# A mixture-of-experts phase that scatters its rows instead of gathering them

### What does this kernel compute?

```python
def _L0_ffn_ref(x, router_w, gate_up_w, down_w, shared_gate_w, shared_up_w, shared_down_w):
    ...
    logits = jnp.einsum('btc,ec->bte', x, router_w)
    top_vals, top_idx = jax.lax.top_k(logits, TOP_K)          # 2 of 16 experts
    gates = jax.nn.sigmoid(top_vals)
    ...
    gu = jnp.einsum('nc,ech->neh', xf, gate_up_w)
    gate, up = jnp.split(gu, 2, axis=-1)
    h = jax.nn.silu(gate) * up
    out_all = jnp.einsum('neh,ehc->nec', h, down_w)
    moe = jnp.einsum('ne,nec->nc', w_full, out_all).reshape(Bb, Tt, C)
    ...
    shared = jnp.einsum('bts,cs->btc', jax.nn.silu(sg) * su, shared_down_w)
    return moe + shared
x = x + 0.5 * _L0_ffn_ref(_layernorm(x, axis=-1), ...)
x = x + _L0_attn_ref(_layernorm(x, axis=-1), ...)
x = x + 0.5 * _L0_ffn_ref(_layernorm(x, axis=-1), ...)
```

### Which lines change?

In the third phase the order of the work is turned round. The front gives each expert a region of its own in DRAM (33 blocks of 128 rows). Step by step it computes the place of each choice (a running count is carried from step to step) and scatters the normalised row, with the pair's number in an extra 129th column, straight to its place: 8 indirect DMAs per step. Each region is closed by a blank block of 128 rows. The rank block is gone; a small table, made at the end of the front, tells which block of which expert each of the 79 tiles is. The expert block loads a tile with a plain DMA whose address comes from a register, and scatters the tile's output rows by the pair number that came with them into a table of pairs; rows beyond an expert's list go to spare rows. The last block loads the pairs in token order with plain DMAs and adds them (`PairRows`, as the front does for the layer before). The shared expert's gate and up products move into the front, its down products into the expert block.

```diff
+GROUPS = 2 * BATCH + 1
+ROW = D + 1
+BLOCKS = TILES + 1
...
+def units_at(i):
+    first = 2 * max(i - 2, 0)
+    return first, (2 * (i - 1) if i >= 2 else first)
...
+def front_scatter(nc, core, tag, combine, shared):
+    S = SEQ_TILES
+    ring = 3
+    tiles = 2 * PAIRS
...
+    with Scope(nc, tag) as s, nc.Block(no_gpsimd_drain=True) as block:
+        norm = [s.sb(f"norm{k}", [P, 2, BATCH, ROW]) for k in range(ring)]
...
+        back = PairRows(s, *combine, depth=4)
+        @block.sync
+        def _(sp):
+            for j in range(back.depth):
+                back.load(sp, j)
+            for j in range(back.depth, S):
+                back.load(sp, j)
+            sp.wait_ge(ends_ready, 1)
+            for e in range(FFN_EXPERTS):
+                n = sp.value_load(row_end[0:1, e:e + 1], min_val=0, max_val=(FFN_EXPERTS * BLOCKS - 1) * P)
+                sp.dma_start(core.expert_rows[bass.ds(n, P), :], blank[:]).then_inc(blanked, 16)
+            sp.wait_ge(blanked, 16 * FFN_EXPERTS)
+        @block.gpsimd
+        def _(pool):
+            for i in range(S + 1):
+                if i < S:
+                    pool.wait_ge(stats_ready, i + 1)
+                    if i >= 2:
+                        pool.wait_ge(norm_ready, i - 1)
+                    pool.tensor_tensor(rstd[i % 2][:], var_eps[i % 2][:], core.c("minus_half")[:, 0:BATCH], ALU.pow).then_inc(root_ready, 1)
+                    pool.wait_ge(root_ready, i + 1)
+                    pool.tensor_tensor(offset[i % 2][:], neg_mean[i % 2][:], rstd[i % 2][:], ALU.mult).then_inc(scale_ready, 1)
+                j = i - 1
+                if j >= 0:
+                    pool.wait_ge(copied, j + 1)
+                    pool.wait_ge(slots_ready, j + 1)
+                    for k in range(2):
+                        for b in range(BATCH):
+                            g = k * BATCH + b
+                            pool.indirect_dma_start(
+                                out=core.expert_rows, out_offset=bass.IndirectOffsetOnAxis(ap=slot_int[:, j, g:g + 1], axis=0),
+                                in_=norm[j % ring][:, k, b, :], in_offset=None,
+                            ).then_inc(scattered[j % ring], 16)
+            for k in range(ring):
+                pool.wait_ge(scattered[k], 16 * 2 * BATCH * len(range(k, S, ring)))
+        @block.scalar
+        def _(act):
+            def normalise(j):
+                act.wait_ge(scale_ready, j + 1)
+                if j >= ring:
+                    act.wait_ge(turned, j - ring + 1)
+                    act.wait_ge(scattered[j % ring], 16 * 2 * BATCH * (j // ring))
+                for b in range(BATCH):
+                    last = nc.scalar.activation(norm[j % ring][:, 0, b, 0:D], core.x[:, b, j, :], ACT.Identity,
+                                                bias=offset[j % 2][:, b:b + 1], scale=rstd[j % 2][:, b:b + 1])
+                last.then_inc(norm_ready, 1)
...
+            def second_copy(j):
+                act.wait_ge(norm_ready, j + 1)
+                nc.scalar.activation(norm[j % ring][:, 1, :, 0:D], norm[j % ring][:, 0, :, 0:D], ACT.Copy).then_inc(copied, 1)
...
+            for i in range(S + 2):
+                if i < S:
+                    normalise(i)
+                    copy_turned(i)
+                if 0 <= i - 1 < S:
+                    copy_logits(i - 1)
+                if i < S:
+                    second_copy(i)
+                for n in range(*units_at(i)):
+                    units.keep(nc, act, n, 0)
...
+            def measure(j):
+                xj = core.x[:, :, j, :]
+                back.add(nc, vec, xj, j)
+                for b in range(BATCH):
+                    last = nc.vector.bn_stats(stats[j % 2][:, b, :], xj[:, b, :])
+                link(last)
+                for b in range(BATCH):
+                    last = nc.vector.bn_aggr(mean_var[j % 2][:, b, :], stats[j % 2][:, b, :])
+                link(last)
+                if j >= 2:
+                    vec.wait_ge(scale_ready, j - 1)
+                nc.vector.tensor_scalar(neg_mean[j % 2][:], mean_var[j % 2][:, :, 0], -1.0, None, ALU.mult)
+                nc.vector.tensor_scalar(var_eps[j % 2][:], mean_var[j % 2][:, :, 1], LN_EPS, None, ALU.add).then_inc(stats_ready, 1)
+            def choose(j):
+                mine = picks[j % 2]
+                lead = core.c("lead") if j == 0 else upto[(j - 1) % 2][:, :, GROUPS - 1]
+                nc.vector.tensor_copy(mine[:, :, 0], lead)
+                vec.wait_ge(logits_read, j + 1)
+                top_two(nc, link, logits[:, :, j, :], core.c("rev"),
+                        [mine[:, :, 1 + k * BATCH:1 + (k + 1) * BATCH].rearrange("p e b -> p b e") for k in range(2)],
+                        [core.tops[:, k, :].rearrange("p (b j) -> p b j", b=BATCH)[:, :, j] for k in range(2)],
+                        (same[:], first[:]))
+                flat = lambda ap: ap.rearrange("p e g -> p (e g)")
+                nc.vector.tensor_tensor_scan(flat(upto[j % 2][:]), core.c("restart9"), flat(mine[:]), 0.0, ALU.mult, ALU.add
+                                             ).then_inc(picked, 1)
+            def slots(j):
+                if j >= ring:
+                    vec.wait_ge(scattered[j % ring], 16 * 2 * BATCH * (j // ring))
+                codes = core.c("codes").rearrange("p (k b j) -> p k b j", k=2, b=BATCH)[:, :, :, j]
+                nc.vector.tensor_copy(norm[j % ring][:, :, :, D].bitcast(I32), codes)
+                vec.wait_ge(placed, j + 1)
+                by_group = lambda ap: ap.rearrange("p e g -> p g e")
+                place = place_ps[:, 0:FFN_EXPERTS * 2 * BATCH].rearrange("p (e g) -> p e g", e=FFN_EXPERTS)
+                nc.vector.tensor_tensor(chosen[:], by_group(place), by_group(picks[j % 2][:, :, 1:]), ALU.mult).then_inc(place_read, 1)
+                vec.wait_ge(place_read, j + 1)
+                link(nc.vector.tensor_reduce(slot[:], chosen[:], axis=AX, op=ALU.add))
+                nc.vector.tensor_copy(slot_int[:, j, :], slot[:]).then_inc(slots_ready, 1)
+                vec.wait_ge(slots_ready, j + 1)
+            def table():
...
+                link(nc.vector.tensor_tensor_scan(ends[rows, :], core.c("ones")[rows, :], used[rows, :], 0.0, ALU.mult, ALU.add))
...
+            for i in range(S + 1):
+                if i < S:
+                    measure(i)
+                if i >= 1:
+                    choose(i - 1)
+                    slots(i - 1)
+            nc.vector.sem_inc(tops_ready, 1)
+            table()
+        @block.tensor
+        def _(pe):
...
+            def place(j):
+                pe.wait_ge(picked, j + 1)
+                if j >= 1:
+                    pe.wait_ge(place_read, j)
+                out = place_ps[:, 0:FFN_EXPERTS * 2 * BATCH].rearrange("p (e g) -> p e g", e=FFN_EXPERTS)
+                nc.tensor.matmul(out, core.ones16[:], upto[j % 2][:, :, 1:], start=True, stop=False)
+                nc.tensor.matmul(out, core.const16[:, 0:P], picks[j % 2][:, :, 1:], start=False, stop=True).then_inc(placed, 1)
+            for i in range(S + 2):
+                if i < S:
+                    turn(i)
+                    route(i)
+                lo, hi = units_at(i)
+                if hi > lo:
+                    units.product(nc, pe, core, lo, 0)
+                if 0 <= i - 1 < S:
+                    place(i - 1)
+                for n in range(lo + 1, hi):
+                    units.product(nc, pe, core, n, 0)
+                if i == S:
+                    pe.wait_ge(place_read, S)
+                    nc.tensor.matmul(place_ps[0:tiles, 0:FFN_EXPERTS], core.ones16[:, 0:tiles], upto[(S - 1) % 2][:, :, GROUPS - 1],
+                                     start=True, stop=True).then_inc(totals_done, 1)
...
+def ffn_scatter(nc, core, tag, shared):
+        @block.sync
+        def _(sp):
+            for i in range(PAIRS):
+                if i >= ring:
+                    sp.wait_ge(turned, i - ring + 1)
+                    sp.wait_ge(code_read, i - ring + 1)
+                for h in range(width(i)):
+                    n = sp.value_load(core.tile_block[0:1, 2 * i + h:2 * i + h + 1], min_val=0, max_val=FFN_EXPERTS * BLOCKS - 1)
+                    sp.dma_start(rows[i % ring][:, h, :], core.expert_rows[bass.ds(n * P, P), :]).then_inc(arrived[i % ring], 16)
+        @block.gpsimd
+        def _(pool):
+            for q in range(PAIRS):
+                pool.wait_ge(target_ready, q + 1)
+                pool.wait_ge(out_copied, q + 1)
+                for h in range(width(q)):
+                    n = 2 * q + h
+                    pool.indirect_dma_start(
+                        out=core.ffn_pairs, out_offset=bass.IndirectOffsetOnAxis(ap=target[:, n:n + 1], axis=0),
+                        in_=out[q % deep][:, h, :], in_offset=None,
+                    ).then_inc(stored[q % deep], 16)
+            for k in range(deep):
```

(162 more changed lines are left out.)

91 lines of the change are left out of this document (added).

### Where does the old version spend its time?

How to read it: one execution, slowest core, us unless ns; L and a number is a source line. 1 busy time by engine, 2 the same in 40 slices (tenths; PEclk the granted TensorE clock), 3 DMA queues, 4 the chain that set the end, 5 groups by cost and what they waited for, 6 DMA issues and landing times. The chain is left out here.

```text
span 795.1 us, 10219 instructions
## 1 busy us (share of the span) xinstructions
PE 554.1 (70%) x2934; PEld 415.6 (52%) x2934; DVE 369.0 (46%) x1046; ACT 267.5 (34%) x665; POOL 415.1 (52%) x461
## 2 busy tenths in 40 slices
PE   4984799984058999987149999444328888778760
PEld 4742688773035677766137767333226666545330
DVE  5584244441146999745822222096662333225442
ACT  5652234442023657633023242143103444322100
POOL 5114677761578683101067776352027777527775
PEclk9998699998555999975559999855557999889885
DMA  7151834364711121000012132272002444723332
GB/s 211 54 176 42 247 103 100 102 86 104 209 48 43 30 68 28 27 15 26 0 43 48 50 54 46 77 189 66 14 8 73 109 111 106 77 61 78 78 79 66
DMA packets 81616, 62.64 MB, mean 79 GB/s; under 512 B 9398, under 2 KB 74043, under 8 KB 81564
## 3 DMA queue, kind: packets, MB, share of 16 engines
q1 hardware_dynamic: 69852, 37.98, 16.5%
q0 software_dynamic: 11712, 24.01, 15.1%
HBM read 36.39 MB, written 25.56 MB: 78 GB/s over the span
## 5 line engine op out<-in xcount | busy, mean ns | idle before, releaser
L750 POOL DMA_INDIRECT ffn_rows<-norm_rows,core_gather_id x158 | 152.9, 968 | 87.3 <-issue 39.0
L777 PE MATMUL ffn_gu_ps<-core_gate_up,ffn_rows_t 128*128 x316 | 94.8, 425 | 31.9 <-issue 17.9
L848 DVE TENSOR_TENSOR ffn_hid<-ffn_gate,ffn_gu_ps 128x256 f32<-128x256 f32 x80 | 33.4, 418 | 152.4 <-ACT ffn_gate L820 148.7
L777 PEld LDWEIGHTS ffn_gu_ps<-core_gate_up,ffn_rows_t 128*128 128x128 f32 x316 | 57.0, 201 | 53.8 <-issue 48.8
L282 POOL DMA_INDIRECT attn_back<-ffn_out_rows,core_back_slot x64 | 64.2, 1003 | 37.2 <-POOLq L165 18.8
L282 POOL DMA_INDIRECT last_back<-ffn_out_rows,core_back_slot x64 | 60.5, 946 | 37.5 <-issue 19.2
L820 ACT ACTIVATE ffn_gate<-ffn_gu_ps 128x256 f32<-128x256 f32 x80 | 30.4, 381 | 85.7 <-PE ffn_gu_ps L777 85.7
L1484 ACT ACTIVATE moe_hid<-moe_hid_ps,core_b 128x320 f32<-128x320 f32 x64 | 33.5, 527 | 54.2 <-PE moe_hid_ps L1457 53.6
L1413 POOL DMA_INDIRECT moe_rows<-moe_rows,core_gather_id x40 | 38.4, 959 | 24.8 <-SPq L1390 12.9
L794 PE MATMUL ffn_out_ps<-core_down,ffn_hid_t 128*128 x316 | 50.2, 283 | 0.5 <-ACT ffn_out L827 0.4
L1423 POOL DMA_INDIRECT moe_pairs<-moe_out,core_scatter_id x40 | 39.1, 977 | 20.5 <-issue 11.3
(11 more groups left out here) (196 smaller groups left out, 1168.9 us busy)
## 6 DMA issues: line engine op xcount, KB each, us to landing
ffn_out_rows<-ffn_out SPq DMA_DIRECT2D x78, 128.0 KB
norm_rows<-front_norm SPq DMA_DIRECT2D x16, 256.0 KB, 2.3
moe_pairs<-core_zero SPq DMA_DIRECT2D x4, 1024.0 KB
core_moe_w<-in_w SPq DMA_DIRECT2D x16, 256.0 KB, 6.4
front_pair<-moe_pairs SPq DMA_DIRECT2D x8, 512.0 KB, 4.5
ffn_rows<-norm_rows,core_gather_id POOLq DMA_INDIRECT x158, 2.6
core_x<-in_x SPq DMA_DIRECT2D x8, 256.0 KB, 4.9
core_gate_up<-in_gate_up SPq DMA_DIRECT2D x1, 2048.0 KB, 8.3
```

Source lines behind the costliest of these rows:

```text
L750: pool.indirect_dma_start(out=rows[i % ring][:, h, :], out_offset=None, in_=core.norm_rows, in_offset=bass.IndirectOffsetOnAxis(ap=core.ga ...
L777: last = nc.tensor.matmul(gu_ps[q % 2][:, h, :], rows_t[q % 2][:, h * P:(h + 1) * P], core.gate_up[:, expert[2 * q + h], :], start=True, s ...
L848: nc.vector.tensor_tensor(hid[q % 2][:, 0:width(q), :], gate[q % 2][:, 0:width(q), :], gu_ps[q % 2][:, 0:width(q), FFN_HID:], ALU.mult).th ...
```

### How long did it take before?

| | |
|---|---|
| time, median of 3 | 797.65 us (795.56 to 804.86) |
| profiled execution, time / span | 796.9 us / 795.1 us |
| busy share of the span: PE, DVE, ACT, POOL | 70%, 46%, 34%, 52% |
| mean granted TensorE clock | 0.816 |
| chain that ended last | POOL, `last_back` gathers of L282, 7%; issue 3% |
| `last_back` gathers, L282 | 64, 60.5 us busy, 37.5 us idle before them |
| expert gathers of both FFN phases, L750 | 158, 152.9 us busy, 87.3 us idle before them |

### What did the forecast say?

From 508 us on, front steps were taken as bound by GpSimd's 12 us with VectorE just under it. Front plus 30, expert block plus 3, end minus 54, about minus 21 us: 777 us, range 757 to 803.

### What happened to the run time?

New time over old: 1.0625, so slower.

The kernel became slower: 848.33 us, median of 10 executions (843.71 to 854.89), against 797.61 us for the kernel before, median of 10 (795.49 to 804.86). The ratio is 1.0625, with a 95% interval of 1.0588 to 1.0662. I had forecast 777 us.

What follows compares the result with a forecast made beforehand.

Steps and rivals of the forecast that it cites:

- VectorE's work per step: In the front: VectorE's work per step was estimated at 10 to 11 us, just under GpSimd's 12.
- a front that ends at 628 us: The front with its landing ends at about 628 us instead of 598, first scatter at 533 us; plus 30.
- GpSimd's cost per step: In the front: 64 scatters of 1.25 us, 80 us, plus about 1.9 us six times; some 92 us.
- The opposing case: Front steps do not overlap, 16 us instead of 12; front ends near 658, kernel 807 us; slower by over 1%: 0.18.
- The expert block, forecast at 112 to 114 us: The expert block takes in the shared down products, 112 to 114 us instead of 110, until 741; plus 3.
- The end, forecast at 33 us: The last block shrinks from 87 us to pair loads and 64 sums, 33 us with waits and last store; minus 54.

### Why was the prediction wrong?

The main cause: the new front works in eight steps, and in it the eight scatters of a step stand in a circle of waits with the selection of the next step, so a step takes 22.4 us where GpSimd's own work in it is 11.3 us. GpSimd issues the power of a step only behind eight scatters of an earlier one; ScalarE normalises with that power before it copies logits that have long been there; TensorE runs the place products behind the transposes of the normalised rows; and the next scatters wait for the places. With ScalarE's logits copy and TensorE's place products moved ahead of the next step's normalising and transposes, and nothing else changed, the kernel took 786.76 us instead of 848.33; the step fell to 11.8 us (this is called the reordered kernel from here on). With GpSimd's power behind the fourth scatter instead of the eighth it took 815.41 us, and the step fell by 5.2 us, about what four scatters cost (5.0 us). With ScalarE's copy moved alone it took 839.94 us, and the step stayed at 22.3 us.

A queue's order alone made these instructions wait, although their operands were ready: in one step GpSimd had the variance for its power at 561.1 us and started it at 567.92 us, behind the scatters, and ScalarE copied at 572.63 us logits that had been there since 552.5 us. The Trainium skill says this of the queues ("TensorE: Matmul & The Clock Gate", "Architectural detail: the array is 16× 32×32, not 1× 128×128"): "ACT/DVE are strict FIFO; GPSIMD is per-Q7 strict FIFO" (first in, first out), and TensorE may pull weight loads ahead of running matmuls. The traces agree: once the steps had begun, ScalarE stood 68 us in six waits before its normalising, with logits ready behind it, and with ScalarE's copy moved alone the place products' weight load started 0.85 us before its product, but still behind the transposes.

The steps of the prediction, one by one:

- **"VectorE's work per step I estimate at 10 to 11 us, just under GpSimd's 12", hence a front that ends at 628 us.** This is the step that failed. It compared the busy times of two engines and took them for overlapping, so that a step would take 12 us; it took 22.4 us. The front ended at 699.9 us, 72 us later than forecast, and that is the whole miss: 848 minus 777 is 71 us. Of the 72 us, 62 are the steps (154 us from the first scatter to the last, where 92 were forecast), 7.5 are what follows the last scatter (10.5 us to the next block's first load instead of 3), and 2.6 are the later first scatter. GpSimd's cost per step was right: in the reordered kernel, where the order allows the overlap, the 64 scatters ran from first to last in 92 us, which is the figure forecast. VectorE's was put too high: it was busy for 8.2 us in a step.
- **The opposing case: steps that do not overlap, 16 us each, 807 us.** The direction was right and it was too small. The wait was named as that from selection to slot to scatter, which took 7.8 us from the logits copy on; the circle also holds the eight scatters (10.0 us), the power and offset (1.3 us) and the way through normalising and transposing to the logits copy (3.4 us). The order of the instructions shows this circle; it could have been found in the kernel's text, without a trace.
- **The blank blocks.** The forecast left them out. SyncE issues 16 of them, each at an address read from a register, and takes 17.4 us for it (679.9 to 697.3 us), while the last scatter was issued by 690.3 us; the next block's first load follows at 699.9 us. In the reordered kernel they run from 617.3 to 634.6 us and the last scatter is issued by 622.2 us, so there some 12 us of them lie open: its front ends at 637.1 us, 9 us behind the forecast although its steps are as forecast. That they set the end of the front is read from the traces; a kernel without that wait was not tried.
- **The expert block, forecast at 112 to 114 us.** It took 119 us, in the reordered kernel too. GpSimd's 79 operations moved from the head of the tile pipeline to its tail: the first scatter starts at 715.3 us, 15.4 us behind the first load, and from there 79 scatters take 102 us, 1.29 us each. This is read from the trace alone.
- **The end, forecast at 33 us.** It took 26 us. The first pair load landed 4.1 us after its issue, and that is the only load for which VectorE waited; the 64 sums took 18.8 us behind it. The misses of these two blocks, plus 6 and minus 7 us, cancel.

The profile of the front also shows why busy shares gave no warning. The Trainium skill ("Perfetto Trace Analysis", "Identifying Performance Opportunities" with its part "Optimization Strategy") says that improving a kernel generally means improving its most-contended engine, and that one then looks for that engine's gaps and for what it waits for. In this front the busiest engine, GpSimd, worked 74 us of 192, and the reordered kernel, 62 us faster, left its work as it was (73 us). What shrank, as the second half of that advice would have it, was its idle time before the scatters, from 94 to 30 us: the waits between the engines decided.

### What carries over to other kernels?

Before engines' busy times are compared as if they overlapped, follow one step through every queue: for each engine write down what stands ahead of the instruction that the next step needs, and see whether the line of waits comes back to where it began. When long work is put into a queue that also holds a short operation which everything else needs (here eight scatters, 10.0 us, ahead of a power and offset of 1.3 us), look for the stage's period there. A stage in which several engines each wait about as long, once per step and for one another, is likely to be a circle. What a move in one queue gives has to be read along the circle: here GpSimd's move alone took out 5.2 us a step, ScalarE's alone nothing (22.3 us), because TensorE's queue still held the place products back, and ScalarE's and TensorE's together took out 10.6 us.

### What did the runs show that I had not expected?

The 16 blank writes on SyncE, each with its address read into a register ahead of it, took 17.4 us, 1.14 us from the start of one to the next, although the profile gives the issue of one only 0.33 us. Scatters of 516-byte rows to scattered places cost GpSimd hardly more than gathers of 512-byte rows: 0.97 us and a gap of 0.30 us, against 0.94 and 0.30.
